# Gated experts: gate rows of the first chunk made inside attention, a ring of five hidden tiles, and masking and routing steps of VectorE placed elsewhere

**Trace summary.** One profiled execution on the slowest core, in us unless ns is written; L12 is line 12 of the kernel. 1 busy time (PEld: TensorE's weight loads), 2 busy tenths in 40 slices (PEclk: granted clock), 3 DMA queues, 4 the chain that ended last, 5 costly groups with the idle time before them and its releaser, 6 DMA issues. The chain is left out here.

```text
span 1244.8 us, 26265 instructions
## 1 busy us (share of the span) xinstructions
PE 1107.6 (89%) x9170; PEld 835.1 (67%) x9170; DVE 998.2 (80%) x2545; ACT 692.9 (56%) x1350; POOL 477.3 (38%) x437
## 2 busy tenths in 40 slices
PE   4898988888988689999999999899779999999996
PEld 2566766666666466667666776667557777777774
DVE  2678898889889688888888888887548988989886
ACT  2467677767667435454445544445435566665664
POOL 1122232222223246565665665556412223232332
PEclk8789899999899889999999999999979999999998
DMA  4445554554464143333333333332054554455541
GB/s 123 131 129 170 154 156 140 169 151 144 151 176 136 39 147 105 107 100 95 104 95 100 101 116 121 107 102 88 11 132 131 137 132 134 133 137 140 131 135 26
DMA packets 121268, 150.47 MB, mean 121 GB/s; under 512 B 31792, under 2 KB 74672, under 8 KB 121136
## 3 DMA queue, kind: packets, MB, share of 16 engines
q1 hardware_dynamic: 121136, 148.79, 41.7%
HBM read 113.80 MB, written 34.93 MB: 119 GB/s over the span
## 5 line engine op out<-in xcount | busy, mean ns | idle before, releaser
L951 POOL TENSOR_TENSOR hl<-hg,hh 128x512 fp32r<-128x512 f32 x176 | 236.9, 1354 | 190.2 <-ACT hh L1089 189.3
L1089 ACT CAST hh<-hg 128x512 fp32r<-128x512 f32 x256 | 157.1, 619 | 212.9 <-DVE hg L1182 212.5
L1182 DVE SCALAR_TENSOR_TENSOR hg<-psH,gs 128x512 f32<-128x512 f32 x256 | 173.1, 681 | 47.4 <-PE psH L1053 43.0
L1520 ACT ACTIVATE sg<-psgate 128x512 f32<-128x512 f32 x144 | 85.7, 595 | 89.1 <-PE psup L1481 88.4
L1060 PE MATMUL psOut<-hh,Wouth 128*128 128x512 f32 x256 | 110.6, 432 | 27.1 <-POOL hl L951 13.3
L1460 POOL TENSOR_TENSOR hl<-hg,hh 128x512 fp32r<-128x512 f32 x48 | 66.6, 1387 | 166.7 <-ACT hh L1527 164.8
L1566 DVE TENSOR_TENSOR tu<-sg,cwb 128x512 f32<-128x512 f32 x128 | 93.8, 733 | 43.8 <-issue 24.9
L581 ACT COPY PT<-psP 128x512 f32<-128x512 f32 x128 | 74.7, 584 | 94.7 <-PE psP L476 94.6
L1527 ACT CAST hh<-hg 128x512 fp32r<-128x512 f32 x144 | 88.6, 615 | 33.8 <-DVE hg L1569 33.8
L1051 PE MATMUL psH<-XTh,Winh 128*128 128x512 f32 x256 | 106.7, 417 | 0.0
L1053 PE MATMUL psH<-XTh,Winl 128*128 128x512 f32 x256 | 101.6, 397 | 0.0
(11 more groups left out here) (225 smaller groups left out, 2562.7 us busy)
## 6 DMA issues: line engine op xcount, KB each, us to landing
gs<-gate_rows SPq DMA_DIRECT2D x128, 256.0 KB, 4.1
cwb<-cw_rows SPq DMA_DIRECT2D x256, 128.0 KB, 3.1
KS<-k_parts SPq DMA_DIRECT2D x64, 200.0 KB, 4.3
QS<-q_parts SPq DMA_DIRECT2D x64, 128.0 KB, 2.9
xr<-x_rows SPq DMA_DIRECT2D x32, 256.0 KB, 2.9
k_parts<-khi SPq DMA_DIRECT2D x32, 200.0 KB, 2.3
k_parts<-klo SPq DMA_DIRECT2D x32, 200.0 KB, 2.3
x_rows<-x2s SPq DMA_DIRECT2D x17, 256.0 KB, 2.0
```

The costliest lines, as they stand in the source:

```text
L951: pool.tensor_tensor(hl[:, u % 4], hg[:, u % 4], hh[:, u % 4].bitcast(F32), ALU.subtract).then_inc(lo_made["gpsimd"], 1)
L1089: act.copy(hh[:, u % 4], hg[:, u % 4]).then_inc(hi_made, 1)
L1182: stt(hg[:, u % 4], psH[g % HELD][:], 0.0, gs[:, u // 2], ALU.max, ALU.mult).then_inc(gated, 1)
```

**Timings so far.**

| | us |
|---|---|
| median of 3 runs | 1245.42 |
| lowest, highest | 1242.15, 1245.88 |
| the profiled execution, its own time | 1246.55 |
| its span | 1244.8 |
| PE busy | 1107.6 (89%) |
| DVE busy | 998.2 (80%) |
| ACT busy | 692.9 (56%) |
| POOL busy | 477.3 (38%) |

**Task.**

```python
h = relu(einsum('edi,bsi->bsed', proj_in, x))          # 8 experts, 256 hidden
o = einsum('eid,bsed->bsei', proj_out, h)
onehot = one_hot(ensembles, E)                          # 64 expert numbers (0 to 7) per token
gate = einsum('bks,bkse->bse', weights, onehot)         # sum of the weights of each expert
x = layernorm(x + einsum('bsei,bse->bsi', o, gate))
probs = softmax(xf @ Wr); topk_p, topk_i = top_k(probs, 2)   # routing of the next part
```

**Change tried.** It takes the body c = -1 out of the gated stage. The sums of chunk 0's gates are made in attention's chunk 0: SyncE loads numbers and weights there, GpSimd compares and multiplies, two experts at a time, VectorE sums after its units 1, 3, 5 and 6, TensorE turns the sums at the end of the chunk ("G g"), and SyncE stores the rows. The gated stage begins with the spreading of these rows. Chunk 1's masks are all made in the gated stage's chunk 0.

In every chunk of the gated stage the rings get five tiles (RING1), the lag becomes 4 units, 13 of 16 rests are GpSimd's, the masks stand in pairs after units 1, 2, 8 and 9, a sum over four experts becomes two over two experts, and the steps that finish a chunk come a unit or two later. The diff, cut:

```diff
+ATTENTION = Plan([...], {(0, UNITS - 1): ["G g"]})
@@ attention, SyncE
+                if c < 0:
+                    for src, dst in ((ctx_w, first_wts), (itok, first_ids)):
+                        tokens = src[bass.ds(0, BC)].rearrange("(t b) s k -> b s t k", b=2)
+                        for b2 in range(2):
+                            sp.dma_start(dst[L * b2:L * b2 + L], tokens[b2]).then_inc(first_loaded, 16)
+                if c == 0:
+                    b, n = spare_bank(0, "G g")
+                    sp.wait_ge(emptied[b], n)
+                    sp.dma_start(k.gate_rows, x1T[0:E1]).then_inc(first_stored, 16)
@@ attention, GpSimd, after the x + bias of chunk 1
+                if c == 0:
+                    pool.wait_ge(first_loaded, 64)
+                    for pair in range(E1 // 2):
+                        wait(pool, first_sum, pair - 1)
+                        masks = first_masked[pair % 2]
+                        for n in range(2):
+                            pool.tensor_scalar(masks[:, :, n], first_ids, float(2 * pair + n), None, ALU.is_equal
+                                               ).then_inc(first_equal, 1)
+                        pool.wait_ge(first_equal, 2 * pair + 2)
+                        weights_twice = first_wts.rearrange("p t (a l) -> p t a l", a=1).to_broadcast([P, TC, 2, L])
+                        pool.tensor_tensor(masks, masks, weights_twice, ALU.mult).then_inc(first_mask, 1)
@@ attention, TensorE
+                    if name == "G g":
+                        pe.wait_ge(first_sum, E1 // 2)
+                        for t in range(TC):
+                            last = pe.transpose(bank[0:E1, P * t:P * t + P], first_gates[:, t], ident[:])
@@ attention, VectorE
+                    if c == 0 and u in (1, 3, 5, 6):
+                        pair = (1, 3, 5, 6).index(u)
+                        dve.wait_ge(first_mask, pair + 1)
+                        dve.reduce_sum(first_gates[:, :, 2 * pair:2 * pair + 2], first_masked[pair % 2], axis=X_AXIS
+                                       ).then_inc(first_sum, 1)
@@ gated stage
-LAG1 = 3
-POOL1 = (0, 1, 2, 4, 5, 6, 8, 9, 11, 12, 14)
+LAG1 = 4
+RING1 = 5
+POOL1 = (0, 1, 2, 3, 4, 5, 7, 8, 10, 11, 12, 13, 14)
-MASKS = {0: HALF, 1: HALF + 1, 2: HALF + 2, 3: HALF + 3, 9: 0, 10: 1, 11: 2, 14: 3}
+MASKS = {1: (HALF, HALF + 1), 2: (HALF + 2, HALF + 3), 8: (0, 1), 9: (2, 3)}
+FIRST_MASKS = {1: (0, 1), 2: (2, 3), 5: (HALF, HALF + 1), 6: (HALF + 2, HALF + 3)}
-TOTALS = {6: 1, 15: 0}
+TOTALS = {3: (1, 0), 4: (1, 1), 11: (0, 0), 14: (0, 1)}
-        hg = sb("hg", [P, 4, CW])
+        hg = sb("hg", [P, RING1, CW])
-        hh, hl = sb("hh", [P, 4, CW], F32R), sb("hl", [P, 4, CW], F32R)
+        hh, hl = sb("hh", [P, RING1, CW], F32R), sb("hl", [P, RING1, CW], F32R)
-            load(0, 0)
+            spread_rows(-1, 0, 2)
+            load(1, 1)
+            spread_rows(-1, 2, E1)
             sp.dma_start(Wr[:], wr).then_inc(loaded, 16)
-            load(1, 1)
             fetch(0)
             fetch(1)
-            for c in range(-1, NCH + 1):
+            for c in range(NCH + 1):
-                    if at == (4, 1):          # residual (F oT)
+                    if at == (5, 1):
-                    elif at == (13, 2):       # routing weights
+                    elif at == (15, 2):
-            run_bodies(pe, body)
+            run_bodies(pe, body, 0)
```

More of the change, by code:

```diff
@@ L88, with __init__ @@
 class Plan:
-    def __init__(self, slots, extra=None):
+    def __init__(self, slots, extra=None, first=-1):
         self.slots, self.extra = slots, extra or {}
         self.place = {}
-        for c in range(-1, NCH + 1):
+        for c in range(first, NCH + 1):
             for u in range(len(slots)):
@@ L107, in now @@
         return names + self.extra.get((c, u), [])
-ATTENTION = Plan([first + early + late for first, early, late in SLOTS])
+ATTENTION = Plan([first + early + late for first, early, late in SLOTS], {(0, UNITS - 1): ["G g"]})
 spare_bank = ATTENTION.at
@@ L116, in loads_of, with run_bodies @@
     return 16 * c + 32 - 16 * par
-def run_bodies(engine, body):
-    body(-1, 1, scores=False, prepare=True, finish=False)
+def run_bodies(engine, body, first=-1):
+    if first < 0:
+        body(-1, 1, scores=False, prepare=True, finish=False)
     body(0, 0, scores=True, prepare=True, finish=False)
@@ L127, in run_bodies, with attention @@
     body(NCH, 0, scores=False, prepare=False, finish=True)
-def attention(nc, k, x, wq, bq, wk, bk, wv, bv, wo, bo, sample_idx, weights):
+def attention(nc, k, x, wq, bq, wk, bk, wv, bv, wo, bo, sample_idx, weights, ctx_w, itok):
     with ExitStack() as ctx:
@@ L184, in attention @@
         x1s, x1T = sb("x1s", [P, TC, D]), sb("x1T", [P, CW])
+        first_wts, first_ids = x1s[:, :, 0:L], onorm[:].rearrange("p t h d -> p t (h d)")[:, :, 0:L].bitcast(I32)
+        first_masked = [y[:].rearrange("p t (e l) -> p t e l", l=L), x1T[:].rearrange("p (t e l) -> p t e l", t=TC, l=L)]
+        first_gates = rden[:, :, 0:E1]
         stage = sb("stage", [P, PIECE, P])
@@ L226, in attention @@
         own_v = sem("vector_results")
+        first_loaded, first_equal = sem("first_chunk_gates_loaded"), sem("first_chunk_experts_found")
+        first_mask, first_sum = sem("first_chunk_gates_masked"), sem("first_chunk_gates_summed")
+        first_stored = sem("first_chunk_gates_stored")
         WEIGHTS, SAMPLED, FOLDED = 16 * 8, 6, 3
@@ L514, in body @@
                         item(name)
+                    if (c, u) == (0, UNITS - 1):
+                        item("G g")
             run_bodies(pe, body)
@@ L528, in item @@
                     act.wait_ge(filled[b], n)
-                    if name == "A xT":
+                    if name == "G g":
+                        act.copy(x1T[0:E1], bank[0:E1]).then_inc(emptied[b], 1)
+                    elif name == "A xT":
                         act.copy(xT[:, :, 0:L], bank[:].rearrange("p (b l) -> p b l", l=L)).then_inc(emptied[b], 1)
@@ L559, in item @@
                     elif name == "F x1T":
+                        if c == 1:
+                            act.wait_ge(first_stored, 16)
                         act.copy(x1T[:], bank[:]).then_inc(emptied[b], 1)
@@ L698, in divide @@
                     wait(dve, normed, c - 1)
+                    if c == 1:
+                        b, n = spare_bank(0, "G g")
+                        dve.wait_ge(filled[b], n)
                     dve.reciprocal(rden[:], O9[prv][:, :, :, HD]).then_inc(divided, 1)
@@ L892, in spread_gates @@
             def spread_gates(c):
[L893 to L898, removed]
                 b, n = GATED.at(c, "A gc")
                 sp.wait_ge(emptied[b], n)
-                first = HALF if c < 0 else 0
                 if c < NCH - 1:
-                    store_rows(c, first, E1)
+                    store_rows(c, 0, E1)
                 if c >= 2:
@@ L906, in spread_gates @@
                 if c < NCH - 1:
-                    sp.wait_ge(GT_stored, 16 * (c + 3))
-                    spread_rows(c, first, E1)
+                    sp.wait_ge(GT_stored, 16 * (c + 1))
+                    spread_rows(c, 0, E1)
             def fetch(c):
                 sp.dma_start(xr[:, c % 2], k.x1_rows[c]).then_inc(x_back[c % 2], 16)
-            load(0, 0)
+            spread_rows(-1, 0, 2)
+            load(1, 1)
+            spread_rows(-1, 2, E1)
             sp.dma_start(Wr[:], wr).then_inc(loaded, 16)
-            load(1, 1)
             fetch(0)
             fetch(1)
-            for c in range(-1, NCH + 1):
-                if c >= 0 and c + 2 < NCH:
-                    sp.wait_ge(masked, PICKS * (c + 1))
+            for c in range(NCH + 1):
+                if c + 2 < NCH:
+                    wait(sp, masked, PICKS * c)
                     load(c + 2, c % 2)
@@ L948, in body @@
                     if scores and u in POOL1:
-                        wait(pool, added, U1 * c + u - 3)
+                        n = (U1 * c + u) % RING1
+                        wait(pool, added, U1 * c + u - RING1 + 1)
                         pool.wait_ge(hi_made, U1 * c + u + 1)
-                        pool.tensor_tensor(hl[:, u % 4], hg[:, u % 4], hh[:, u % 4].bitcast(F32), ALU.subtract
+                        pool.tensor_tensor(hl[:, n], hg[:, n], hh[:, n].bitcast(F32), ALU.subtract
                                            ).then_inc(lo_made["gpsimd"], 1)
@@ L961, in body @@
                                            ).then_inc(last_lo, 1)
-                    if u == 5 and finish:
+                    if u == 6 and finish:
                         pool.wait_ge(var_made, 2 * c)
@@ L966, in body @@
                         pool.tensor_tensor(shift[:], nmean[:], rstd[:], ALU.mult).then_inc(shift_made, 1)
-                    if u == 9 and finish:
+                    if u == 11 and finish:
                         chunk = bass.ds((c - 1) * CW, CW)
@@ L971, in body @@
```

(77 more changed lines are left out.)

27 lines of the change are left out of this document (13 added, 14 removed).

**Estimate beforehand.** The prediction took TensorE to bound the gated stage's steady part. Its terms summed as 1245.4 - 8 - 13 + 2 = 1226 us, 8 times in 10 between 1209 and 1240.

**Outcome.** Faster: a run takes 3.3% less time than it did.

The changed kernel takes 1204.63 us (median of four runs, 1202.53 to 1205.58) against 1245.65 us of the kernel before in the same runs: ratio 0.967, 95% interval 0.9642 to 0.9697, 41 us less.

A forecast was written before the change was run, and what follows sets the result against it.

The forecast's parts named there:

- The hole between the stages: Between attention and the gated stage: first gated unit at about 432 us, not 441.78, some 10 us earlier; net 8 us saved.
- 2 us back for chunk 0: Gated stage's chunk 0: about 2 us lost to TensorE's low clock in its first units and to all chunk 1's masks.
- The steady part: Gated stage's chunks, bounded by TensorE: half of 27 us of waits for rests over 16 chunks should go, 13 us.
- the fourth unit of lag: Steady part of the gated stage: a lag of four units gives the chain one unit, 1.77 us, more.
- two fewer rests in a chunk: Steady part of the gated stage: VectorE is freed of 2 x 0.86 us per chunk; GpSimd's 13 rests fit.
- the stake: Gated stage, 500 to 850 us: TensorE idle 21.1 us ahead of the first adding matmul; 27 us over 16 chunks.
- Attention's first chunk: Attention's chunk 0: four VectorE sums and about 11 us of GpSimd masking; VectorE may wait, about 2 us lost.
- my three terms: Hole between stages, 8 us saved; steady part of the gated stage, 13 us saved; attention's chunk 0, 2 us lost.

**Why the prediction was wrong: right sign, half the size, and the wrong part of the change.**

**The hole between the stages: right.** I said that the first gated unit would come some 10 us earlier, as nothing would be left ahead of it but a spread of 4 us. From the stage's first DMA to the first gated unit the kernel before took 14.20 us and the changed one 3.59, 10.6 us less. I gave 2 us back for chunk 0, and that was about right: from its first gated unit to that of chunk 1 the kernel before took 28.0 us and the changed one 28.4, while the mean of chunks 2 to 14 fell from 28.2 to 25.7 us. TensorE's granted clock over chunk 0 was 0.99 before and is 0.86 now; what that costs and what chunk 1's masks cost is not parted. This loss is inside the stage's 412.9 us.

**The steady part: wrong in cause and size.** I said that the fourth unit of lag would give the chain of a unit more time, that two fewer rests in a chunk would free VectorE, and that this would save half of 27 us of waits for rests, 13 us. From the first to the last gated unit the stage fell by 37.4 us (450.3 to 412.9). Lag and rings were not needed for it: with lag 3 and rings of four put back and all else changed, the kernel took 1200.16 us and the stage 411.2 us, while lag 4 and rings of five put into the kernel before, with the norm a unit later as they need it, made it slower, 1268.32 against 1243.08 us. Nor was the smaller number of rests on VectorE needed: with five on VectorE again, but those of units 3, 6, 9, 12 and 15, the kernel took 1205.6 us.

The main cause is where GpSimd's and VectorE's work stands in their programs beside the work of the chunk before, not how much of it there is. In the kernel before TensorE waited for two rests in each chunk, and they are the same two in every chunk between 500 and 850 us, 0.8 to 0.9 us each and 20 us in all. The change takes both waits away, at two places; these two edits alone, made in the kernel before, gave 19 of the stage's 37 us.

- *The rests beside the norm.* In the kernel before unit 6 was rounded by 566.4 us, but GpSimd made the power and the shift for the norm of the chunk before first and began the rest at 567.89; TensorE stood 0.81 us for it. The change gave this rest to VectorE and that of unit 7 to GpSimd, and moved the norm one unit later. At that new place the share matters more: with the rests of units 6 and 7 exchanged in the changed kernel, and nothing else, it took 1232.53 us and not 1204.63, 28 us more. GpSimd's rest of unit 6 then stood ahead of its power, VectorE stood 3.05 us in each chunk before the rest of unit 7, whose rounding was behind the normalising on ScalarE, and TensorE 2.17 us before the normalised rows. With GpSimd's old eleven rests the changed kernel took 1240.02 us. The Trainium skill ("PSUM — Partial Sum Buffer", section "Engine vs sequencer instructions") says that the queues of ScalarE, VectorE and GpSimd are strictly first in, first out; these traces agree, with an engine that has other work idle for 3.05 us behind one that waits.
- *The routing steps.* In the kernel before the steps at units 12 and 13 took VectorE 2.8 and 1.9 us where TensorE needs 1.6 us for a unit; the rest of unit 13 was rounded by 579.9 us and begun at 581.12, and TensorE stood 0.85 us for it. The change spread the steps over units 12 to 15 and gave this rest to GpSimd. With the steps alone put back the kernel took 1225.53 us, 21 us more, and the two units 3.1 and 2.8 us, since the last step now ran into GpSimd's rest of unit 13 (1.07 us where it had taken 0.22).

The masks alone at their old places cost 7 us (1211.75 us). These numbers don't add up: the losses overlap, each was taken with the rest of the change in place, and the first two are larger than what the kernel before paid at these places. The direct measure is from the other side: the kernel before with five other rests on VectorE (units 3, 6, 9, 12 and 15) and the routing spread, and with its own lag, rings, masks and place of the norm, took 1225.9 against 1246.62 us, gave 19 of the stage's 37 us, and lost both waits for rests. So the two edits are about half of the gain by themselves. How the other 18 us divide is not settled: one part is the wait for the output's copy (0.6 us in each chunk before and with the two edits alone, 0.3 us in all in the changed kernel between 500 and 850 us, back at 0.5 us with the old masks), another the normalised rows (0.94 us per chunk with the two edits alone, 0.76 in the changed kernel). The old masks cost 5 us of the changed kernel's stage and the two more rests on VectorE 3. The norm's move by one unit was not tried alone; with the two edits alone GpSimd's power still stands behind the rest of unit 5, and ScalarE 1.8 us before the normalising (1.3 in the changed kernel).

**What I left uncounted.** I took the stake from one group, 21.1 us idle in 350 us, and halved it. The same trace had TensorE 8.4% idle at the full clock (274.69 us busy of 300), 38 us over the stage, with three waits in each chunk. The third, 6.9 us for the output's copy to be turned, was in a group that I did not price. That the 38 us are so near the 37 gained is luck. TensorE's idle time in the stage fell from 38.5 to 15.7 us, by 22.8; the other 14.6 us went out of its busy time, for the same 256 units. The first adding matmul took 435 ns in the mean before and 396 after, about 10 us over 256 units (an estimate): the profile models the ends of matmuls, and seems to count a part of the waiting as busy.

**Attention's first chunk: the term was mis-sized.** I said 2 us lost to four sums and GpSimd's masks. From VectorE's first shifted scores of chunk 0 to those of chunk 1 the kernel before took 24.1 us and the changed one 32.0. VectorE stands 8.0 us before its first sum, after unit 1:

```profile
40.15 0.69 DVE L801 TENSOR_REDUCE rden<-y 128x8 f32<-128x512 f32 x1 [7.98 <-POOL y L381]
```

GpSimd could start the masks only after a split of weights and a sum that are earlier in its program, and the first of these waited for its DMA until 33.94 us:

```profile
33.94 0.61 POOL L393 CAST Winh<-stage 128x512 fp32r<-128x512 f32 x1 [20.43 <-DMA stage<-in_w_in]
34.63 1.26 POOL L395 TENSOR_TENSOR Winl<-stage,Winh 128x512 fp32r<-128x512 f32 x1
35.85 1.26 POOL L370 TENSOR_TENSOR xbb<-xin,bof 128x512 f32<-128x512 f32 x1
37.08 1.69 POOL L377 TENSOR_SCALAR y<-onorm 128x256 f32<-128x256 int32 x2
38.85 1.26 POOL L381 TENSOR_TENSOR y<-y,x1s 128x512 f32<-128x512 f32 x1
```

The masks themselves took about what I estimated (11.9 us of GpSimd, four times 1.66 to 1.77 and 1.26); their start was the cost. In the eight traces with this attention chunk 0 took 28.8 to 33.0 us, in the three with the old one 23.9 to 24.1, so 5 to 9 us are lost here. The +7.0 us at the end of attention is less certain: that mark lies between 424.7 and 434.7 us in the three traces of the old attention and between 428.2 and 438.8 in the eight of the new. A first sum placed later was not tried.

The sum of the measured terms, 1245 + 7 - 11 - 37 = 1204, is the time; of my three terms the first held, the second was a third of what came, the third a quarter to less than half.

**What to carry to other kernels.**

With several engines that each run one program, ask of every piece of work what it stands behind and what waits behind it: which of two equal units an engine takes can be worth 2% of the kernel (28 us here) when a norm of the chunk before passes through the same three engines. Price a stage by the bounding engine's whole idle share at full clock and not by one group, as a first measure, then find every wait in one chunk and which piece of work it is for. The waits that came from such order here went without a longer lag or a deeper ring; and a step moved by one unit can fall behind other work, so its new neighbours have to be looked at too. An experiment that puts one edit back prices it beside the new order, not beside the old one: the two prices here, 28 and 21 us, sum to more than the 37 us of the whole stage, and the two edits alone gave 19. Work moved ahead onto an idle engine starts when that engine's program gets there, not when the engine is idle.

**What the runs showed of the hardware.**

VectorE's operations with two SBUF inputs stretch when GpSimd is at work. In the kernel before a rest started at 573.85 us, inside a GpSimd operation of 573.62 to 574.90, took 1.59 us where such a rest takes 0.68, and the next one of GpSimd, begun at 574.86, took 1.74 and not 1.3:

```profile
573.62 1.28 POOL L970 TENSOR_TENSOR XTl<-x2T,XTh 128x512 fp32r<-128x512 f32 x1
573.85 1.59 DVE L1189 TENSOR_TENSOR hl<-hg,hh 128x512 fp32r<-128x512 f32 x1
...
574.86 1.74 POOL L951 TENSOR_TENSOR hl<-hg,hh 128x512 fp32r<-128x512 f32 x1
```

Two operations of the routing, on 128x64, stretch too. The product with the reciprocal took 0.23 us in the mean in the kernel before with other rests on VectorE and the routing spread, 0.86 us in the kernel before, and 1.04 us, at most 1.16, in the changed kernel with the routing put back; the last subtraction took 0.21, 0.22 and 1.07 us (500 to 850 us in each); gating, one of whose inputs is in PSUM, stayed at 0.67 to 0.69 us in every trace. The Trainium skill ("SBUF — State Buffer", section "🔬 SBUF: two separate sides") says that a VectorE operation with two SBUF inputs and a GpSimd operation that reads SBUF lock each other out for a whole instruction; the 1.59 us agree. It adds to the cost of a crowded unit, and with the routing spread the product is at 0.65 us in the changed kernel; how much of the gain is its share no run here parts.

Comparing 128x256 integers with a constant took GpSimd 0.83 to 0.89 us (1.66 to 1.77 for two); a product of 128x512, with twice the elements, took it 1.26 us.
